# A recurrent layer, its FFN and a routed expert layer on one core: the scan side of three quads spread over nine FFN steps, raw x into the input products, two late groups, and ReLU first in the expert stage

## The chip, the cores and the metric

One core of one Trainium2 chip. The metric is device microseconds of one execution. A profiled execution has a span (first to last instruction in the trace) and its own time, a little longer.

## The reference

Input x has 16 sequences of 512 tokens with 128 features. Of every token:

```
xn = layernorm(x)
u  = rmsnorm(xn) * ssm_norm_w
h_t = lam * h_(t-1) + B_w u_t            (32 states, a scan over the 512 tokens of a sequence)
x1 = xn + C_w h + D_skip * u
z  = rmsnorm(x1) * ffn_norm_w
s  = x1 + w2 (silu(w1 z) * (w3 z))       (hidden width 344)
logits = xn Wg;  the two largest of 8 experts, their softmax weights rescaled to sum 1
y  = sum over the two experts of weight * (W2 relu(W1 xn + b1) + b2)      (hidden width 256)
out = x + s * silu(y)
```

All in float32. D_skip, the norm weights, b1 and b2 are not trivial.

## The kernel before

One program of five engine queues, each with an order written out by hand; semaphores tie them. A *group* g (0 to 15) is one sequence: 512 tokens, four tiles of 128. A *quad* is four groups. A token's row of `rows` has three blocks of 130 columns: the sum s (S0), x itself (X0) and u (U0), with token number and weights between them.

**Scan side of a quad.** Statistics per token on DVE (`stats`, `norm_factors`), powers on GpSimd (`a_pow`, `rstd_pow`, `norm_scales`: the factors a_all, shift, rstd, q, rrms), u = a*x + shift (`u_tiles`, ScalarE; groups 0 to 3 half on DVE). TensorE transposes u (`u_transpose`), ScalarE copies it (`u_T_copy`), TensorE multiplies by B and the router's weights (`in_product`), ScalarE copies both results (`in_copy`). Four groups' B products are transposed (`bu_transpose`) to 128 rows (4 groups x 32 states) by 512 tokens, DVE runs one scan of 512 columns, the states are split into a high and a low part (`hs_high`, `hs_low`), and TensorE makes four outputs (`state_output`, three matmuls each); `residual` adds them to v = (Dw + q)*u, which GpSimd makes in two products (`v_tiles`: factor L350, multiply L353).

**Routing.** DVE finds the top two (`route`), `route_gap` and `route_hot` make a one-hot row over 28 pairs of experts, `rank_products` count on TensorE, and `rank_rows`, `page_counting`, `places`, `next_pages` on DVE give every token its row in a table `slots` in DRAM (91 tiles of 128 rows, each tile of one pair; seven `pad` writes of 2.5 MB fill it first). `row_ends` (GpSimd) puts the weights into the row.

**FFN step i** (16 steps): TensorE makes hidden products of group i in three chunks (`hidden`, six matmuls each), ScalarE SiLU, DVE `gate_value`, and in step i + 1 `ffn_product` and `second_residual` (s_done). z of group i + 2 is prepared beside it: `square` on ScalarE, the power rz (`z_scale_factor`) on GpSimd, `z_scale` (z = x1*rz) on GpSimd for groups 0 to 7 (`POOL_ZS`) and on DVE after, `z_transpose`, `z_high`, `z_low`. The scan side of quad 1 stands in steps 0 to 2, of quad 2 in steps 2 to 4, of quad 3 in steps 4 to 6: in even steps four transposes and products, in odd steps scan and outputs.

**Scatters.** GpSimd sends finished groups to `slots` with indirect DMAs, one a tile (`scatter`, L401), by a table `SCATTERS` of steps. The last `LATE` = 3 groups send their rows before the sums are there (`scatter_before_sums`, L409) and the sums after the last step (`scatter_sums`, L421). SP loads the slots when all rows are there.

**Expert stage.** 91 tiles t: `x_transpose` for two tiles, `first_product` (8 matmul records), ReLU on ScalarE (`relu`, L670), `second_product` (8 records, whose weights are ReLU's output), DVE mixes, SiLU, GpSimd multiplies by the sum (`gated`, L474), DVE adds x, GpSimd stores by token number (`store`, L478). ScalarE also copies transposed x (`x_T_copy`, L663) and picks the two experts' W1 (`W1_pick`, L654). TensorE's order is: x_transpose (even t), first_product(t + 1), second_product(t).

## Time and profile before

| | |
|---|---|
| Time, median of 3 runs (lowest, highest) | 442.44 us (442.30, 443.69) |
| Profiled execution: time, span | 442.14 us, 440.4 us |
| Busy share of the span: TensorE, its weight loads, DVE, ScalarE, GpSimd | 84, 76, 65, 53, 72% |
| Chain that ended last: TensorE, GpSimd, issue, DVE, ScalarE | 43, 21, 13, 8, 7% |
| Costliest in it: second product into `state`, scatters L401, first product, second product into `ffn`, ReLU | 12, 10, 10, 9, 6% |
| GpSimd's multiply L474, store L478, mean | 477 ns, 1016 ns |
| Loads of W1_row0 and of b2 (512 KB each), issue to landing | 11.1 us, 4.2 us |
| Mean granted TensorE clock | 0.953 |

"L401" is line 401 of the kernel. PE is TensorE, PEld its weight loads, DVE VectorE, ACT ScalarE, POOL GpSimd, SP SyncE. In a row of the timeline stand start, duration, engine, line, operation and tiles, and in brackets the idle time of the engine before it and what ended it. Matmul records overlap: two that follow each other at once differ in their starts by less than a record lasts.

### The profile page before, as it was taken

How to read it: one execution, taken by the hardware profiler on the slowest of the kernel's cores; microseconds unless marked ns; L12 is line 12 of the kernel's file. 1: busy time of each engine (PE TensorE's matmuls, PEld its weight loads, DVE VectorE, ACT ScalarE, POOL GpSimd, SP SyncE). 2: the span in 40 equal slices, each digit the busy share in tenths (PEclk: the TensorE clock that was granted, in tenths of full speed). 3: DMA queues.
4: the chain of work that ended last, by engine and by line, in shares of the span. 5: the costliest groups of instructions: out<-in, count | busy, mean ns of one | idle time of the engine just before them, and what ended most of it. 6: DMA issues, size and time to landing. Idle time of an engine off the chain costs nothing.

```text
span 440.4 us, 9471 instructions
## 1 busy us (share of the span) xinstructions
PE 368.1 (84%) x2620; PEld 333.4 (76%) x2620; DVE 285.3 (65%) x1009; ACT 232.0 (53%) x683; POOL 315.4 (72%) x406
## 2 busy tenths in 40 slices
PE   0664878997998999899779999999999999999910
PEld 0563757885887788788569999999999999999900
DVE  5768599877877667465315666658766666677630
ACT  1532843755655255232226767667667676676600
POOL 3969575897798877877773577588677676676780
PEclk9998698998999999999969999999999999999975
DMA  7889999901211233253484244446545444333000
GB/s 208 230 239 350 332 355 339 328 14 73 110 38 39 109 147 128 111 175 147 151 247 102 64 128 128 126 118 173 142 125 140 122 116 126 96 98 82 3 1 0
DMA packets 59019, 63.38 MB, mean 144 GB/s; under 512 B 7698, under 2 KB 53998, under 8 KB 58967
## 3 DMA queue, kind: packets, MB, share of 16 engines
q1 hardware_dynamic: 50088, 44.76, 36.0%
q0 software_dynamic: 7392, 17.80, 11.2%
q8 instruction: 23, 0.38, 0.4%
q10 hardware_dynamic: 1488, 0.22, 0.3%
q14 instruction: 28, 0.23, 0.2%
HBM read 26.79 MB, written 37.71 MB: 146 GB/s over the span
## 4 chain that ended last, share of the span: by engine, by line
PE 43%; POOL 21%; issue 13%; DVE 8%; ACT 7%; DMA 3%; ACTq 2%; SPq 0%; POOLq 0%; DVEq 0%
PE state L1267 12%; POOL slots L401 10%; PE hid L1255 10%; PE ffn L1267 9%; ACT hid_T L670 6%; POOL slots L409 3%; POOL rz L376 2%; PE inp L1096 2%; DMA lam_raw<-n_L_attn_log_lambda_dram 1%; PE inp L1245 1%; PE turn L1245 1%; PE ffn L1160 1%; PE ffn L1123 1%; POOL rows L350 1%; DVE gate L861 1%
## 5 line engine op out<-in xcount | busy, mean ns | idle before, releaser
L478 POOL DMA_INDIRECT out_dram<-rows x91 | 92.5, 1016 | 45.3 <-DVE rows L1044 25.2
L1255 PE MATMUL hid<-x_T,W_pair 128*128 128x128 f32 x728 | 96.0, 275 | 0.0
L1255 PEld LDWEIGHTS hid<-x_T,W_pair 128*128 128x128 f32 x728 | 88.5, 192 | 0.0
L654 ACT ACTIVATE W_pair<-W_all 128x256 f32 x182 | 65.9, 420 | 0.0
L401 POOL DMA_INDIRECT slots<-rows,place_i x52 | 53.4, 1027 | 15.5 <-issue 15.5
L1267 PE MATMUL state<-W_all,hid_T 128*128 x368 | 53.1, 287 | 6.8 <-ACT hid_T L670 6.8
L670 ACT ACTIVATE hid_T<-hid 128x512 f32<-128x512 f32 x91 | 54.1, 595 | 5.9 <-PE hid L1255 5.9
L1267 PEld LDWEIGHTS state<-W_all,hid_T 128*128 128x128 f32 x368 | 44.5, 191 | 15.1 <-issue 15.0
L474 POOL TENSOR_TENSOR rows<-rows 128x128 f32<-128x128 f32 x91 | 43.3, 477 | 15.6 <-ACT rows L674 13.4
L563 ACT ACTIVATE gate<-hid 128x512 f32<-128x512 f32 (+1 forms) x48 | 28.1, 593 | 44.6 <-PE hid L1074 44.5
L1160 PE MATMUL ffn<-w2T,gate 128*128 128x128 f32 x372 | 48.1, 281 | 0.0
L1160 PEld LDWEIGHTS ffn<-w2T,gate 128*128 128x128 f32 x372 | 46.9, 198 | 1.3
L1267 PE MATMUL ffn<-W_all,hid_T 128*128 x360 | 47.5, 275 | 0.0
L1034 DVE SCALAR_TENSOR_TENSOR rows<-state,rows 128x128 f32<-128x128 f32 x46 | 16.1, 350 | 43.5 <-PE state L1267 27.9
L1267 PEld LDWEIGHTS ffn<-W_all,hid_T 128*128 128x128 f32 x360 | 43.8, 192 | 0.0
L861 DVE TENSOR_TENSOR gate<-hid,gate 128x512 f32<-128x512 f32 (+1 forms) x48 | 32.2, 684 | 13.6 <-PE hid L1074 8.9
L1044 DVE TENSOR_TENSOR rows<-rows 128x128 f32<-128x128 f32 x91 | 29.8, 329 | 9.2 <-POOL rows L474 9.1
L1023 DVE TENSOR_SCALAR rows<-W_row,rows 128x128 f32 x91 | 31.2, 343 | 4.4 <-DVE rows L1044 2.3
L1028 DVE SCALAR_TENSOR_TENSOR rows<-W_row,rows 128x128 f32<-128x128 f32 x91 | 33.2, 365 | 0.2 <-DVE rows L1023 0.2
L663 ACT ACTIVATE x_T<-turn 128x256 f32<-128x256 f32 x23 | 8.8, 383 | 35.3 <-PE turn L1245 35.3
L1072 PE MATMUL hid<-z_hi,w1T_hi 128*128 128x512 f32 (+1 forms) x48 | 21.1, 440 | 4.0 <-DVE gate L861 4.0
L663 ACT ACTIVATE x_T<-inp 128x256 f32<-128x256 f32 (+1 forms) x23 | 8.7, 379 | 29.1 <-PE inp L1245 29.1
(199 smaller groups left out, 756.4 us busy)
## 6 DMA issues: line engine op xcount, KB each, us to landing
slots<-pad_row SPq DMA_DIRECT2D x7, 2535.0 KB, 24.3
rows<-slots SPq DMA_DIRECT2D x91, 130.0 KB, 2.2
rows<-slots SPq DMA_DIRECT2D x91, 65.0 KB, 2.3
rows<-in_L_attn_x_dram SPq DMA_DIRECT2D x16, 256.0 KB, 10.8
out_dram<-rows POOLq DMA_INDIRECT x91, 2.3
W_all<-in_L_ffn_W_dram SPq DMA_DIRECT2D x2, 512.0 KB, 7.7
W_row<-in_L_ffn_W_dram SPq DMA_DIRECT2D x2, 512.0 KB, 11.1
slots<-rows,place_i POOLq DMA_INDIRECT x64, 3.7
```

Of the source, the lines that this page charges most:

```text
L401: nc.gpsimd.indirect_dma_start(slots.ap(), bass.IndirectOffsetOnAxis(ap=place_i[:, t:t + 1], axis=0), rows[:, t, :], None).then_inc(scatte ...
L474: nc.gpsimd.tensor_tensor(gated_of(t), row_of(t)[:, S0:S0 + D], silu_of(t), ALU.mult).then_inc(gated_done, 1)
L478: nc.gpsimd.indirect_dma_start(out_rows, bass.IndirectOffsetOnAxis(ap=row_of(t)[:, TOKEN:TOKEN + 1].bitcast(U32), axis=0), out_of(t), None ...
L654: made = nc.scalar.activation(W1_pair[t % W1_RING][:, k], W1_all[:, bass.ds(of[k], 1), :].rearrange("p o h -> p (o h)"), ACT.Copy)
L670: nc.scalar.activation(hid_T[t % 2][:], wide[t % 4][:], ACT.Relu).then_inc(relu_done, 1)
L861: nc.vector.tensor_tensor(gate[n % GATES][0:k, :], hid[n % 2 * 2 + 1][0:k, :], gate[n % GATES][0:k, :], ALU.mult).then_inc(gv_done, 1)
L1023: nc.vector.tensor_scalar(bias_of(t), b2_all[:, bass.ds(of[0], 1), :].rearrange("p o d -> p (o d)"), row_of(t)[:, S_LO:S_LO + 1], None, AL ...
L1028: nc.vector.scalar_tensor_tensor(bias_of(t), b2_all[:, bass.ds(of[1], 1), :].rearrange("p o d -> p (o d)"), row_of(t)[:, S_HI:S_HI + 1], b ...
L1044: nc.vector.tensor_tensor(out_of(t), gated_of(t), row_of(t)[:, X0:X0 + D], ALU.add).then_inc(out_done, 1)
L1160: made = pe.matmul(bank[:, j * D:(j + 1) * D], gate[n % GATES][0:k, of], w2T[0:k, f, :], start=(f == 0), stop=(f == FC - 1))
L1255: made = pe.matmul(wide[t % 4][:, c * P:(c + 1) * P], W[:, c * P:(c + 1) * P], x_T[:, t % 4, :], start=True, stop=True)
L1267: made = pe.matmul(moe[t % 2][:, k * D:(k + 1) * D], hid_T[t % 2][:, (k * HC + c) * P:(k * HC + c + 1) * P], W, start=(c == 0), stop=(c == ...
```

## The change

- **Layout of tokens.** x is loaded as "(p j) d": a partition holds four neighbouring tokens, 2 KB in one piece, where before a tile was 128 neighbouring tokens. The scan's input is therefore written with a step of four columns, and `hs_high` and `hs_low` turn the order by time back to the order by tile. The token numbers follow.
- **Raw x.** `u_transpose` takes x in place of u. The mean is taken out by the weights: in_w_flat = in_w - (column sum)/128, made by one matmul with ones and one DVE operation. The factor a comes in with the copies: `in_copy` has four ScalarE copies with scale and one for the logits (DVE with two products for groups 0 to 3), `route_gap` multiplies the gap by a for quads 1 to 3.
- **v.** The factor of groups 1 to 3 and 8 to 15 is made on ScalarE (`v_factors`, four operations), that of groups 0 and 4 to 7 stays on GpSimd.
- **z.** `POOL_ZS` = 4: z of groups 4 to 15 is made on DVE, in step g - 1, each after its own power on GpSimd (before: two powers of four groups each, of groups 8 to 15).
- **Order.** Groups 4 and 5 are transposed and multiplied before step 0; groups 6 and 7 in step 0, then two groups each in steps 2, 3, 4 and 6. Scans of quads 1 to 3 in steps 1, 5 and 8. Ranks in steps 1, 3, 6, 9. u, factors, v, squares and scatters by tables of steps. bu_tok, logits and bn have two halves.
- **Late groups.** `LATE` = 2; group 13 is sent whole in step 15.
- **W1_row0** is half as large; its second half is loaded after the pads and after the first `W1_shift` (step 9); the second shift is in step 10.
- **Expert stage.** `relu(t)` stands ahead of `x_T_copy`.

```diff
-POOL_ZS = 8
+POOL_ZS = 4
-LATE = 3
+LATE = 2
-    x_v = x.rearrange("b (j p) d -> b p j d", p=P)
+    x_v = x.rearrange("b (p j) d -> b p j d", p=P)
...
-        SCATTERS = {2: (0,), 3: (1, 2), 5: (3, 4), 6: (5,), 7: (13, 6), 8: (14, 7), 9: (15, 8), 10: (9,), 11: (10,), 12: (11,),
-                    13: (12,)}
+        SCATTERS = {4: (0,), 5: (1,), 6: (2,), 7: (4,), 8: (6,), 9: (7,), 10: (9,), 11: (14, 10), 12: (15, 11), 14: (12,), 15: (13,)}
+        MORE_SCATTERS = {6: (3,), 7: (5,), 9: (8,)}
+        FRONT = {0: 6, 2: 8, 3: 10, 4: 12, 6: 14}
+        SCAN = {1: 1, 5: 2, 8: 3}
+        U_STEPS = {0: (5, 6, 7), 1: (8,), 2: (9,), 3: (10,), 4: (11,), 5: (12, 13), 6: (14,), 7: (15,)}
+        FACTOR_STEPS = {1: (8,), 2: (9,), 3: (10,), 4: (11,), 5: (12,), 6: (13,), 7: (14, 15)}
+        V_STEPS = {0: (4, 5, 6, 7), 2: (8,), 3: (9,), 4: (10,), 5: (11,), 6: (12,), 7: (13,), 8: (14, 15)}
+        SQUARES = {0: (2,), 1: (3,), 2: (4,), 3: (5,), 4: (6,), 5: (7,), 6: (8,), 7: (9,), 8: (10,), 9: (11, 12), 10: (13, 14), 11: (15,)}
+        RANK_STEPS = {1: 0, 3: 1, 6: 2, 9: 3}
...
+            def load_W1_row0(k):
+                of = slice(k * E // 2, (k + 1) * E // 2)
+                if k:
+                    sp.wait_ge(W1_shifted, 1)
+                sp.dma_start(W1_row0[:], W1[of, 0:1, :].rearrange("e d h -> d e h")
...
             for i in range(B):                      (GpSimd)
...
+                for g in V_STEPS.get(i, ()):
+                    if i:
+                        v_tiles(g)
                 for g in SCATTERS.get(i, ()):
                     if g < ON_TIME:
                         scatter(g)
                     else:
                         scatter_before_sums(g)
+                for g in SQUARES.get(i, ()):
+                    z_scale_factor(g, 1, g)
+                if i + 2 < POOL_ZS:
+                    z_scale(i + 2)
...
+                for g in MORE_SCATTERS.get(i, ()):
+                    scatter(g)
+                if i in (1, 5, 6, 9):
+                    row_ends((1, 5, 6, 9).index(i))
...
             def in_copy(g):                         (ScalarE)
...
+                for j in range(TT):
+                    t = tile(g, j)
+                    nc.scalar.activation(bu_tok[:, g // 4 % 2, j, g % 4, :], sums[:, j, 0:NS], ACT.Copy, scale=a_all[:, t:t + 1])
+            def v_factors(g):
+                act.wait_ge(Dw_made, 1)
+                act.wait_ge(q_done, g // 4 + 1)
+                for j in range(TT):
+                    t = tile(g, j)
+                    made = nc.scalar.activation(rows[:, t, S0:S0 + D], Dw_row[:], ACT.Identity, bias=q[:, t:t + 1])
...
-                if t % 2 == 0 and 0 <= t // 2 + 1 and t + 2 < SLOT_TILES:
-                    x_T_copy(t // 2 + 1)
                 if 0 <= t < SLOT_TILES:
                     relu(t)
+                if t % 2 == 0 and t + 2 < SLOT_TILES:
+                    x_T_copy(t // 2 + 1)
...
+            def in_copy(g):                         (DVE, groups 0 to 3)
+                nc.vector.tensor_tensor(bu_tok[:, 0, :, g % 4, :], sums[:, :, 0:NS], scales.to_broadcast([P, TT, NS]), ALU.mult)
+                nc.vector.tensor_tensor(logits[:, g * TT:(g + 1) * TT, :], sums[:, :, NS:IN_W], scales.to_broadcast([P, TT, E]),
+                                        ALU.mult).then_inc(in_copied, 1)
...
             for i in range(B):                      (TensorE)
                 hidden(i, 0)
+                if i in SCAN:
+                    bu_transpose(SCAN[i])
+                if i - 1 in SCAN:
+                    state_output(SCAN[i - 1], 2)
                 hidden(i, 1)
+                if i - 1 in SCAN:
+                    state_output(SCAN[i - 1], 3)
                 if i:
                     ffn_product(i - 1, range(0, TT // 2))
+                if i in FRONT:
+                    u_transpose(FRONT[i])
+                if i + 1 < B:
                     z_transpose(i + 1)
                 if i:
                     ffn_product(i - 1, range(TT // 2, TT))
+                if i in FRONT:
+                    in_product(FRONT[i])
+                    u_transpose(FRONT[i] + 1)
+                if i in SCAN:
+                    state_output(SCAN[i], 0)
                 hidden(i, 2)
+                if i in FRONT:
+                    in_product(FRONT[i] + 1)
+                if i in SCAN:
+                    state_output(SCAN[i], 1)
+                if i in RANK_STEPS:
+                    pe.wait_ge(tables_made, 3)
+                    rank_products(RANK_STEPS[i], i - 1)
```

## Rows read from the trace of the kernel before

**Rows 1.** The page, slices of 11 us: GB/s that DMA moved.

```profile
GB/s 208 230 239 350 332 355 339 328 14 73 110 38 39 109 147 128 111 175 147 151 247 102 64 128 128 126 118 173 142 125 140 122 116 126 96 98 82 3 1 0
```

**Rows 2.** Busy time by stage (length; busy of each engine; granted clock, DMA share, GB/s).

```profile
46.60:140.40 93.80, 82.66 (x508) 71.39 (x507) 74.80 (x299) 55.46 (x190) 73.38 (x87) 0.94 0.54 177
...
140.40:217.10 76.70, 74.17 (x462) 63.36 (x460) 46.71 (x83) 27.82 (x73) 61.07 (x56) 1.00 0.38 138
...
230.70:418.50 187.80, 180.98 (x1521) 172.76 (x1519) 125.50 (x443) 128.31 (x356) 128.29 (x172) 1.00 0.42 111
```

**Rows 3.** Timeline of the start, several engines (start, duration, instruction, idle before).

```profile
10.89 2.97 POOL L326 TENSOR_TENSOR a_all<-var_rms,minus_half 128x16 f32<-128x16 f32 x1 [6.51 <-DVE var_rms L730]
...
13.31 0.55 ACT L568 ACTIVATE w1T_hi<-hid,ffn_col 128x344 fp32r<-128x344 f32 x1 [3.47 <-DMA lam_raw<-n_L_attn_log_lambda_dram]
...
29.26 1.22 DVE L832 TENSOR_TENSOR_SCAN hs<-lam,state 128x512 f32<-128x512 f32 x1 [3.56 <-PE state L1103]
...
37.63 0.69 DVE L844 TENSOR_TENSOR rows<-turn,rows 128x512 f32<-128x512 f32 x1
...
46.61 0.77 PE L1072 MATMUL hid<-z_hi,w1T_hi 128*128 128x512 f32 x1
```

**Rows 4.** Timeline of TensorE, FFN stage.

```profile
104.40 0.50 PE L1072 MATMUL state<-C_hi,hs_hi 128*128 128x512 f32 x1 [3.00 <-DVE hs_lo L837]
...
121.19 0.98 PE L1096 MATMUL inp<-in_w,u_T 128*128 128x40 f32 x8
...
137.43 2.30 PE L1123 MATMUL ffn<-one_hot,ones_r 128*128 128x448 f32 x16
...
170.82 0.48 PE L1072 MATMUL hid<-z_hi,w1T_hi 128*88 128x512 f32 x1
...
178.12 0.48 PE L1072 MATMUL hid<-z_hi,w1T_hi 128*88 128x512 f32 x1
```

**Rows 5.** Timeline of GpSimd, DVE and TensorE, second half of the FFN stage.

```profile
145.40 0.63 DVE L809 TENSOR_TENSOR hs<-hs,after_free 128x448 f32<-128x448 f32 x1
...
195.98 1.93 POOL L401 DMA_INDIRECT slots<-rows,place_i  x1 [0.30 <-issue]
...
196.40 0.68 DVE L850 TENSOR_TENSOR z<-rows,rz 128x512 f32<-128x512 f32 x1
...
215.62 0.96 POOL L401 DMA_INDIRECT slots<-rows,place_i  x1 [0.30 <-issue]
...
216.89 0.96 POOL L401 DMA_INDIRECT slots<-rows,place_i  x1 [0.30 <-issue]
...
216.73 0.39 PE L1074 MATMUL hid<-z_hi,w3T_lo 128*88 128x512 f32 x1
```

**Rows 6.** Timeline of TensorE, first expert products.

```profile
228.90 1.95 PE L1255 MATMUL hid<-x_T,W_pair 128*128 128x128 f32 x16
```

**Rows 7.** Timeline of one pair of tiles and the next one's start.

```profile
338.76 0.38 PE L1245 MATMUL inp<-ident,rows 128*128 128x128 f32 x2
...
339.18 0.38 ACT L663 ACTIVATE x_T<-inp 128x256 f32<-128x256 f32 x1 [1.33 <-PE inp L1245]
...
339.46 0.59 ACT L670 ACTIVATE hid_T<-hid 128x512 f32<-128x512 f32 x1
...
340.19 1.15 PE L1267 MATMUL state<-W_all,hid_T 128*128 x8 [0.16 <-ACT hid_T L670]
...
342.97 0.38 PE L1245 MATMUL turn<-ident,rows 128*128 128x128 f32 x2
```

**Rows 8.** Timeline of GpSimd's tail.

```profile
425.84 1.04 POOL L478 DMA_INDIRECT out_dram<-rows  x1 [0.17 <-issue]
```

**Rows 9.** GpSimd by line and form; timeline of DVE, step 11.

```profile
L353 POOL TENSOR_TENSOR rows<-rows 128x512 f32<-128x512 f32 x16 | 21.8, 1361 | 1.3
...
L376 POOL TENSOR_TENSOR rz<-msq,minus_half 128x4 f32<-128x4 f32 x8 | 8.2, 1022 | 0.7
...
184.19 0.69 DVE L850 TENSOR_TENSOR z<-rows,rz 128x512 f32<-128x512 f32 x1 [3.64 <-POOL rz L376]
```

More of the change, by code:

```diff
@@ L223, in states @@
         def states(k, j):
-            return turn if k == 0 and j % 2 == 1 else state
+            return (state, turn, inp, hid[0])[j] if k == 0 else state
         def z_ready(eng, g):
@@ L591, in _ @@
             made.then_inc(w2T_done, 1)
-            hs_high(0)
-            gap_to_tanh(0)
             square(0)
+            u_T_copy(4)
             square(1)
+            u_T_copy(5)
             z_high(0)
+            in_copy(4)
             u_tiles(4)
-            u_tiles(5)
-            z_high(1)
-            u_tiles(6)
-            u_tiles(7)
+            in_copy(5)
             for i in range(B):
-                quad = i // 2 + 1
-                even = i % 2 == 0 and quad < QUADS
-                odd = i % 2 == 1 and quad < QUADS
@@ L637, in _ @@
-                if odd and quad + 1 < QUADS:
-                    u_tiles(4 * quad + 6)
-                    u_tiles(4 * quad + 7)
-                if i == 4:
-                    square(7)
-                    square(8)
-                if i == 5:
-                    for g in range(9, 12):
-                        square(g)
-                if 7 <= i < 9:
-                    square(2 * i - 2)
-                    square(2 * i - 1)
+                if i in SCAN:
+                    hs_high(SCAN[i])
@@ L715, in norm_factors @@
                 of = tiles_of(k)
-                sums = [bn[:, of, i] for i in range(6)]
+                sums = [bn[:, tiles_of(k % 2), i] for i in range(6)]
                 dve.wait_ge(stats_done, 4 * k + 4)
@@ L905, in _ @@
             dve.wait_ge(dve_consts, 1)
-            for g in range(4):
-                stats(g)
-            norm_factors(0)
+            stats(0)
+            stats(1)
             dve.wait_ge(in_loaded, 16 * 3)
@@ new lines, in _ @@
+            in_copy(0)
+            in_copy(1)
+            u_tiles(0)
+            u_tiles(1)
+            in_copy(2)
+            u_tiles(2)
+            in_copy(3)
+            u_tiles(3)
+            scan(0)
+            stats(4)
+            hs_low(0)
+            for g in range(5, 8):
+                stats(g)
+            norm_factors(1)
+            for j in range(TT):
+                residual(0, j)
+            for i in range(2):
+                dve.wait_ge(ffn_hi, i + 1)
+                nc.vector.scalar_tensor_tensor(w13T_lo[i][:], hid[2 + i][:, 0:FF], ffn_col[:, 0:1], w13T_hi[i][:].bitcast(F32),
+                                               ALU.mult, ALU.subtract).then_inc(ffn_lo, 1)
@@ new lines, in _ @@
+            for g in range(8, 12):
+                stats(g)
+            z_low(0)
+            norm_factors(2)
+            route(0)
+            for i in range(B):
+                if i - 1 in RANK_STEPS:
+                    rank_rows(RANK_STEPS[i - 1])
+                gate_value(3 * i)
+                if i in SCAN:
+                    scan(SCAN[i])
+                if i - 1 in SCAN:
+                    residual(SCAN[i - 1], 2)
+                if POOL_ZS <= i + 1 < B:
+                    z_scale(i + 1)
+                gate_value(3 * i + 1)
+                if i in SCAN:
+                    hs_low(SCAN[i])
+                if i - 1 in SCAN:
+                    residual(SCAN[i - 1], 3)
+                if i == 0:
+                    route(1)
+                if i == 1:
+                    route_hot(0)
+                if i in (2, 4, 7, 10):
+                    page_counting((2, 4, 7, 10).index(i))
+                if i == 3:
+                    places(0)
+                if i == 6:
+                    next_pages(1)
+                    route(11)
+                if i == 8:
+                    next_pages(2)
+                if i == 9:
+                    route_gap(3)
+                    route_hot(3)
+                if i + 1 < B:
@@ L995, in _ @@
-                if i >= POOL_ZS - 2 and i + 2 < B:
-                    z_scale(i + 2)
-                if even:
-                    route(4 * quad + 2)
-                if odd:
-                    rank_rows(quad)
-                    residual(quad, 2)
-                    page_counting(quad)
-                if even:
-                    route(4 * quad + 3)
-                    route_gap(quad)
-                if i == 0:
+                    route(2)
+                if i == 1:
+                    stats(14)
+                    stats(15)
@@ L1095, in in_product @@
                     at = j * IN_W
-                    made = pe.matmul(inps(g)[:, at:at + IN_W], u_T[g % 2][:, j * P:(j + 1) * P], in_w[:], start=True, stop=True)
+                    made = pe.matmul(inps(g)[:, at:at + IN_W], u_T[g % 2][:, j * P:(j + 1) * P], in_w_flat[:], start=True, stop=True)
                 made.then_inc(in_mm, 1)
```

416 lines of the change are left out of this document (194 added, 222 removed).

## The prediction

> **What bounds the kernel now.** I read the page's busy shares and its slices first (table above; the DMA slices are [rows 1]), then busy time by stage [rows 2], then single instructions in order of time. The reader is to see in [rows 2] that the program is stages with different limits: a start (0 to 46.6 us), FFN steps 0 to 5 (93.8 us, TensorE busy 82.7), FFN steps 6 to 15 (76.7 us, 74.2 busy), a hand-over of 13.6 us, the expert stage (187.8 us, 181.0 busy) and a tail of 21.9 us with almost no TensorE.
>
> Start: GpSimd's a_all ends at 13.9, the scan starts at 29.26, the last residual ends at 38.3, and the first FFN product starts at 46.6 [rows 3]. FFN: a step without scan work takes 7.30 us (178.12 - 170.82) [rows 4]. Around the hand-over two queues end together: TensorE's last hidden product ends at 217.1 and GpSimd's last whole-row scatter starts at 216.89; scatters stand 1.265 us apart [rows 5]. So shortening TensorE's work alone gives nothing here, both must come forward. TensorE then waits for the slots to be written and loaded, and the first expert product starts at 228.90, 12.0 us after the last scatter's start [rows 6].
>
> Expert stage: one pair of tiles takes 342.97 - 338.76 = 4.21 us. Its pieces, by starts: transposes 0.22, a first product that takes 1.21 until the even second product starts, that one 0.99, then 0.89 and 0.89 for the next first and second product; eight matmuls need 0.89 (the rows show the pair's start, the even second product, and the next pair). The even second product, at 340.19, stands behind ReLU, and ReLU (339.46) behind the copy of x (339.18), which needs this pair's transposes, though ReLU's input was ready at 338.04 [rows 7].
>
> **The change part by part.** The sum is made against the profiled execution, 442.14 us (span 440.4 and 1.74 around it), 0.3 under the median of 442.44.
>
> *ReLU first.* In even tiles ReLU can start at 338.1 and end by 338.7, a microsecond before the 339.87 at which TensorE reaches the second product. That takes out 0.32 of waiting, and 0.10 because the weights of that product (the ReLU's output) can again be loaded beside the matmul before it (the wait written beside it is only 0.16 us, since matmul ends overlap). A pair becomes 4 x 0.89 + 0.22 = 3.78. Next in line is ScalarE: from ReLU's start, 0.48 + 0.28 + 0.72 for ReLU, the copy and the weight pick [rows 7], done about 1.4 us into the pair where the first product of the next pair needs it at 2.0: slack 0.4. GpSimd's gate multiply and store take about 1.70 us a tile when nothing holds them, as in the tail (1.04, 0.17 before it [rows 8], and a multiply of 0.48), 3.40 a pair, under 3.78. I take 3.80: 45 pairs give 171.0 for 187.8, a gain of 16.8. Bounds: nothing (another wait takes the place at once) and 18 (3.77). It isn't negative: the copy, moved 0.5 us back, is wanted 1.9 us later.
>
> *Start.* Products of raw x wait for x and in_w_flat, not for a_all; their scaling is in the copies, DVE's for groups 0 to 3. These can't start before a_all (13.9), nor before C_lo: DVE passes it first, and it needs the small loads, landed at 13.3, then tanh, four ScalarE copies and four DVE operations, at 16.5 [rows 3]. From there: four in_copies with u_tiles between, products 2 and 3 behind the first two copies, ends about 21; bu_transpose 1.1; scan 22.1 to 23.3 (before 29.3 to 30.5); hs_high and hs_low 1.3 with one stats between; twelve state matmuls at 0.43 from 25.0, done at 30.3; residuals done at 31.3 (before 38.3). GpSimd's v multiplies wait for factors made on ScalarE and end at 28.3, so they hold nothing. Squares, rz, z and its transpose, high and low part follow as before (8.3 us from the last residual to the first hidden product). That is 39.6; one step is shorter (row_ends and norm_scales are no longer ahead of rz, about 1.5). First hidden product at 38: 8.6 earlier. Bounds 3 (DVE's stats of groups 8 to 11 or the copy of u_T held up) and 10.
>
> *FFN stage on TensorE.* Fifteen steps of 7.30 and one of 4.2, 2.5 for each pair of front groups (a product takes 0.98 at its longest, 0.82 by starts, transposes 0.44), 3.2 for each scan quad (bu_transpose 0.4 and twelve matmuls at 0.23), 2.3 for each rank product [rows 4], 1.9 for matmuls at half the clock's pace at first: 149.5 before, against 170.5 measured (46.6 to 217.1), so 21 us of stalls, almost all in steps 0 to 5 [rows 2]. After: two groups are done ahead of step 0, so 147.0. Spread over nine steps, the three waits for hs_low remain (they were 1.0, 3.0 and 1.4, the longest is in [rows 4]); I take 12 us of stalls in all. End at 38 + 147 + 12 = 197. DVE, with four more z products of 0.68 [rows 5] and a fourth in_copy form, has about 93 us in steps 1 to 10 where TensorE has 102, ScalarE about 9 to 10 a step: near, but covered; without that cover each is worth up to 1 us a step. A new wait: W1_row0 has half the size, so its second half is loaded (SP, behind seven pad writes) only when DVE has shifted the first, in step 9, and DVE waits for it in step 10. Before, such a load took 11.1 us beside others, and b2's broadcast of like size 4.2 (table above); about 5 us lie between. Queued behind it on DVE is a gate product and so TensorE. I take 0 on the end, since GpSimd is later; 6 at most.
>
> *GpSimd's queue.* This one I expect to set the end. From the first scatter on it has 63 x 1.265 = 79.7 [rows 5], v multiplies of groups 11 to 15 at 1.28 undisturbed (1.36 on average) [rows 9] 6.4, ten msq and pow pairs at 1.3 each (a pow of four columns alone is 1.02) 13.0 [rows 9], rstd and norm of quad 3 with 3.8, row ends 3.8: 106.7. Gone to ScalarE and DVE: eight v factors of about 1.05 and four z products. Long scatters come on top: seven of them from 152.9 on were longer than 0.96, by 6.4 us in all, one is shown in [rows 5]; I take 10. The first scatter needs place 0 (step 3 on DVE) and the pads: DMA falls quiet at about 87 (eight slices of 11 us end at 88) [rows 1]. So the last scatter starts near 87 + 117 = 204, 13 earlier. Bounds: 194 (no long ones) and 213. LATE from 3 to 2 puts group 13's rows into the queue whole and takes out four scatters of sums after the last: these end near 215 instead of 233, beside TensorE's start of the expert stage, which doesn't wait for them; on the path it's nothing.
>
> A long scatter at 195.98 (1.93 for 0.96) has DVE's z product, two inputs in SBUF, at 196.40 inside it; but DVE's 145.40 and 146.06, also two inputs in SBUF, leave the scatters around them at 0.96 [rows 5]. The Trainium skill (SBUF, State Buffer, "Who interferes with whom") says that a DVE instruction with two SBUF inputs contends with any GpSimd instruction that reads SBUF, and that one fully blocks. By the rule every one of 12 z products, 2 W1 shifts and 9 place operations (0.68, 1.2, 0.62) would delay the queue, some 16 us for my 10, an end 6 later; the trace agrees for part of them only.
>
> *Sum.* First expert product at 204 + 12 = 216 (228.9 before), 13 earlier; expert stage 16.8 shorter; tail the same 21.9, stores one behind the other [rows 8]. 442.1 - 13 - 16.8 = 412.3, so 412. By its own bounds it lies between 404 and 420.
>
> **The rivals.** (1) *Expert stage limited by something else*, ScalarE's pick or GpSimd's cycle of the first 20 tiles: half the gain, 442.1 - 13 - 8.4 = 420.7. For: ScalarE has 2.8 us issued in a pair of 3.8; against: the 0.4 slack. (2) *The hand-over doesn't come forward*: GpSimd, already without idle time from 153 on, waits for squares or row ends in steps 4 to 9: 442.1 - 16.8 = 425.3. (3) *Queue free of long scatters and waits*: hand-over 22 earlier, pair 3.78: 442.1 - 22 - 17.6 = 402.5. (4) *Slower*: rz of each group 4 to 15 is now a single product behind one or two scatter groups of 4 x 1.265 = 5.06 in GpSimd's queue, and DVE's z, with it TensorE's z transpose, waits in program order. Place: DVE z_scale in steps 3 to 14. Before, two such waits stood on DVE, 3.4 and 3.64 [rows 9]. If all 12 groups cost TensorE a scatter group more, 61 us: its end goes to 258, the first expert product to 264, 35 later, and 442.1 + 35 - 16.8 = 460. It decides from 43 us of such stalls, 9 of 12 groups. Against it: rz is asked for a step ahead, and GpSimd's idle steps 0 to 3 give a lead. (5) *No effect*, 442: the waits sit elsewhere than the profile says.
>
> **How the numbers follow.** Forecast 0.52 (412), (1) 0.13 (420.7), (2) 0.12 (425.3), (3) 0.12 (402.5), (4) 0.08 (460), (5) 0.03 (442). Leaving out (4), (5) and the edges of (2) and (3): range 399 to 427. Under 0.3% (1.3 us) a measurement tells nothing from no change. Faster 0.89, same 0.03, slower 0.08.
>
> **What would show it.** Right: scan at 22 to 23, first hidden product at 37 to 40; the pair period 3.8 and no wait for hid_T before the even second product; GpSimd without idle time until a last scatter near 204, TensorE's last hidden product before it. Wrong: a period of 4 or more with a wait for the weight pick or x_T; DVE waiting for rz in most steps; first scatter later than 95; DVE waiting for W1_row0 in step 10; clock below full in the expert stage.

## The result and the profile of the changed kernel

The changed kernel takes 429.1 us (median of 4 runs, 428.88 to 429.48) for 442.4: ratio 0.9697, 95% interval 0.9674 to 0.9719. It is 13.3 us faster where 30 were forecast, outside the range of 399 to 427. Of the forecast's two gains the expert stage came almost in full (16.7 us for 16.8) and the hand-over not at all, which is rival (2), 425.3. Another 3.8 us went besides: the first expert product came 3.1 us later than before, and most of the rest is a tail of 22.4 us for 21.9.

Busy time by stage of the changed kernel (us; busy and count of each engine; granted clock; DMA share), to be put beside [rows 2]:

```profile
42.30:140.00 97.70, 88.58 (x552) 76.37 (x553) 74.22 (x316) 67.05 (x232) 63.66 (x83) 0.96 0.55 186
140.00:215.00 75.00, 66.84 (x397) 56.67 (x395) 50.91 (x123) 29.16 (x93) 60.59 (x67) 0.95 0.36 127
215.00:231.90 16.90, 5.76 (x28) 4.93 (x29) 1.11 (x2) 1.60 (x5) 8.66 (x10) 0.60 0.65 206
233.90:405.00 171.10, 170.35 (x1524) 169.94 (x1524) 131.56 (x445) 133.99 (x357) 127.52 (x173) 1.00 0.46 122
```

The last row is the expert stage, 171.1 us for 187.8, in which TensorE waits once, for 0.8 us. The third is the hand-over, from the last hidden product to the first expert product: 16.9 us with TensorE busy for 5.8, where the same stretch took 11.8 us before (217.1 to 228.9; the 13.6 of the prediction runs on to 230.7, the first second product). The FFN stage begins 4.3 us earlier than before and ends 2.1 earlier.

One pair of tiles, TensorE and ScalarE, answers to [rows 7]:

```profile
328.09 0.60 ACT L682 ACTIVATE hid_T<-hid 128x512 f32<-128x512 f32 x1 [0.27 <-PE hid L1315]
...
328.78 0.38 PE L1305 MATMUL turn<-ident,rows 128*128 128x128 f32 x2
...
329.20 0.38 ACT L675 ACTIVATE x_T<-turn 128x256 f32<-128x256 f32 x1 [0.52 <-PE turn L1305]
...
329.89 1.06 PE L1327 MATMUL state<-W_all,hid_T 128*128 x8
...
332.57 0.38 PE L1305 MATMUL inp<-ident,rows 128*128 128x128 f32 x2
```

ReLU now starts at 328.09, 1.1 us ahead of the copy of x (329.20). The even second product (329.89) has no wait and takes 1.06 for 1.15. The pair takes 332.57 - 328.78 = 3.79 us.

GpSimd ahead of its first scatter, and the page work on DVE that this scatter needs:

```profile
81.90 0.20 POOL L397 TENSOR_SCALAR msq<-square_of 128x4 f32<-128x4 f32 x1 [9.45 <-ACT squares L581]
...
88.89 0.18 DVE L839 CAST place_i<-place 128x16 uint32<-128x16 f32 x1
...
93.54 0.20 POOL L397 TENSOR_SCALAR msq<-square_of 128x4 f32<-128x4 f32 x1 [8.34 <-ACT squares L581]
93.82 1.01 POOL L399 TENSOR_TENSOR rz<-msq,minus_half 128x4 f32<-128x4 f32 x1
94.80 2.90 POOL L344 TENSOR_TENSOR a_all<-var_rms,minus_half 128x16 f32<-128x16 f32 x1
97.78 0.22 POOL L346 TENSOR_TENSOR shift<-minus_mean,a_all 128x16 f32<-128x16 f32 x1
97.96 1.28 POOL L377 TENSOR_TENSOR rows<-rows 128x512 f32<-128x512 f32 x1
99.42 1.23 POOL L424 DMA_INDIRECT slots<-rows,place_i  x1 [0.18 <-issue]
```

The places were ready at 89.1. But in program order a scale factor that waits for squares until 93.5, its pow, a pow of 16 columns (a_all) and a v product stood ahead of the scatter, so it started at 99.4.

The hand-over, TensorE and GpSimd, answers to [rows 5, 6]:

```profile
214.60 0.39 PE L1137 MATMUL hid<-z_hi,w3T_lo 128*88 128x512 f32 x1
...
219.97 0.96 POOL L424 DMA_INDIRECT slots<-rows,place_i  x1 [0.30 <-issue]
...
225.06 0.90 PE L1305 MATMUL turn<-ident,rows 128*128 128x128 f32 x2 [10.07 <-DMA rows<-slots]
226.92 1.07 PE L1305 MATMUL inp<-ident,rows 128*128 128x128 f32 x2 [0.95 <-DMA rows<-slots]
227.78 2.77 PE L1223 MATMUL state<-w2T,gate 128*128 128x128 f32 x12
230.34 1.79 PE L1223 MATMUL ffn<-w2T,gate 128*128 128x128 f32 x12
231.98 1.95 PE L1315 MATMUL hid<-x_T,W_pair 128*128 128x128 f32 x16
```

The last whole-row scatter starts at 219.97, 3.1 later than before. Traces of one order differ by up to 1 us here: it starts at 219.0 to 220.0 in three traces with the changed kernel's GpSimd order and at 216.1 to 216.9 in five with the old one. TensorE, done at 215.0, waits 10.1 us for rows, and only behind the transposes come the last FFN products, 4.2 us. The distance from last scatter to first expert product is 12.0 us, as before.

### The profile page after: what moved, and what is told of

Its sections match the earlier page's. It is cut to its first block, busy times and chain, and to the rows that moved or that the text cites. A ratio compares the mean times of both kernels' runs of the same rounds, so it can differ in the third digit from the quotient of the medians.

```text
span 427.4 us, 9549 instructions
## 1 busy us (share of the span) xinstructions
PE 359.7 (84%) x2622; PEld 332.2 (78%) x2622; DVE 292.1 (68%) x1025; ACT 254.6 (60%) x755; POOL 297.9 (70%) x399
## 4 chain that ended last, share of the span: by engine, by line
PE 58%; POOL 15%; issue 10%; ACT 5%; DVE 5%; DMA 1%; ACTq 1%; SPq 0%; POOLq 0%; DVEq 0%
PE hid L1315 18%; PE ffn L1327 9%; PE state L1327 9%; POOL slots L424 8%; PE ffn L1223 4%; PE inp L1159 3%; PE hid L1135 2%; PE hid L1136 2%; PE hid L1137 2%; POOL slots L432 2%; POOL rz L399 2%; PE state L1148 1%; ACT rows L533 1%; PE inp L1305 1%; POOL out_dram L499 1%
## 5 line engine op out<-in xcount | busy, mean ns | idle before, releaser
L424 POOL DMA_INDIRECT slots<-rows,place_i x56 | 57.2, 1021 | 15.8 <-issue 15.6
L666 ACT ACTIVATE W_pair<-W_all 128x256 f32 x182 | 64.8, 408 | 0.0
L886 DVE TENSOR_TENSOR gate<-hid,gate 128x512 f32<-128x512 f32 (+1 forms) x48 | 32.9, 685 | 23.3 <-PE hid L1137 13.3
L1327 PE MATMUL state<-W_all,hid_T 128*128 x368 | 48.8, 276 | 0.0
L1327 PEld LDWEIGHTS ffn<-W_all,hid_T 128*128 128x128 f32 x360 | 43.8, 192 | 0.9 <-issue 0.9
L1086 DVE TENSOR_SCALAR rows<-W_row,rows 128x128 f32 x91 | 35.1, 386 | 4.0 <-DVE rows L1107 2.3
L1091 DVE SCALAR_TENSOR_TENSOR rows<-W_row,rows 128x128 f32<-128x128 f32 x91 | 35.4, 389 | 0.5 <-DVE rows L1086 0.2
L377 POOL TENSOR_TENSOR rows<-rows 128x512 f32<-128x512 f32 x16 | 20.9, 1311 | 7.1 <-ACT rows L560 6.7
L397 POOL TENSOR_SCALAR msq<-square_of 128x4 f32<-128x4 f32 x16 | 3.9, 244 | 27.9 <-ACT squares L581 27.2
L533 ACT ACTIVATE rows<-rows,shift,a_all 128x128 f32<-128x128 f32 x56 | 23.0, 490 | 0.0
```

The lines of the kernel that those rows point to most:

```text
L424: nc.gpsimd.indirect_dma_start(slots.ap(), bass.IndirectOffsetOnAxis(ap=place_i[:, t:t + 1], axis=0), rows[:, t, :], None).then_inc(scatte ...
L666: made = nc.scalar.activation(W1_pair[t % W1_RING][:, k], W1_all[:, bass.ds(of[k], 1), :].rearrange("p o h -> p (o h)"), ACT.Copy)
L886: nc.vector.tensor_tensor(gate[n % GATES][0:k, :], hid[n % 2 * 2 + 1][0:k, :], gate[n % GATES][0:k, :], ALU.mult).then_inc(gv_done, 1)
L1086: nc.vector.tensor_scalar(bias_of(t), b2_all[:, bass.ds(of[0], 1), :].rearrange("p o d -> p (o d)"), row_of(t)[:, S_LO:S_LO + 1], None, AL ...
L1091: nc.vector.scalar_tensor_tensor(bias_of(t), b2_all[:, bass.ds(of[1], 1), :].rearrange("p o d -> p (o d)"), row_of(t)[:, S_HI:S_HI + 1], b ...
L1327: made = pe.matmul(moe[t % 2][:, k * D:(k + 1) * D], hid_T[t % 2][:, (k * HC + c) * P:(k * HC + c + 1) * P], W, start=(c == 0), stop=(c == ...
```

## The experiments

There are five groups of runs. Each had a chip of its own and its own runs of the kernel before (443.0, 443.2, 441.8, 442.7 and 443.1 us). The changed kernel was not run again in them, so a difference from its 429.1 also carries what the chips differ by; for the kernel before that is up to 1.4 us. The names in quotation marks, and "both", "quad 3 early", "page later" and "fifth group earlier", are those under which the texts below speak of a run.

**Which half of the change gives what.** "ReLU alone" is the kernel before with this edit, "old order" the changed kernel with its reverse:

```
-                if t % 2 == 0 and 0 <= t // 2 + 1 and t + 2 < SLOT_TILES:
-                    x_T_copy(t // 2 + 1)
                 if 0 <= t < SLOT_TILES:
                     relu(t)
+                if t % 2 == 0 and 0 <= t // 2 + 1 and t + 2 < SLOT_TILES:
+                    x_T_copy(t // 2 + 1)
```

> The kernel before with only the expert stage's order changed: ReLU ahead of the copy of x in even tiles. Theory (the whole gain of the change, 13.3 us, is the ReLU order, and the new front loses 3 us at the hand-over): the expert stage goes from 187.8 to 171.1 us, the hand-over stays where it was, 442.4 - 16.7 = 425.7 us, 3.4 under the changed kernel's 429.1. Rival (the new front also gives something, and the order alone gives less): 429 to 434 us, pair period above 3.85.

Measured: 425.6 us (425.01 to 426.06), ratio 0.9601 (0.9575 to 0.9627); first expert product at 229.4. From the first second product to the last it is 170.7 us, as in the changed kernel.

> The changed kernel with the old order in the expert stage (copy of x ahead of ReLU). Theory: the new front alone makes the program slower, since the last whole-row scatter starts 3.1 us later than before: 429.1 + 16.7 = 445.8 us. Rival (the front brings a gain of its own through the earlier start and fewer sums scatters after it): 438 to 442 us.

Measured: 446.1 us (445.19 to 446.7), ratio 1.0066 (1.0041 to 1.0091); last scatter at 219.3. Both came as the theory had them. Everything but the two swapped blocks, a few hundred changed lines, costs 3 us. The swap alone beats the changed kernel by 3.5, and the intervals of the two ratios, each against the kernel before on its own chip, don't touch.

**Does GpSimd's queue set the hand-over?** One run lengthens it, one takes stalls out of TensorE and leaves the queue its work:

```
+                if i == 13:
+                    for n in range(5):
+                        nc.gpsimd.tensor_tensor(spare[:, n], rstd[:, 0:TT], minus_half[:, 0:TT], ALU.pow)
```

> The changed kernel with five extra pow instructions of four columns (1.04 us each in its trace) into a spare tile, on GpSimd ahead of group 12's scatters, where TensorE needs nothing more of GpSimd. Theory (GpSimd's queue sets the hand-over, no idle time from 132 us on): everything from there on is 5.2 us later, 434.3 us. Rival (TensorE's last hidden product at 215, or the loads of slots, set it): under 1 us, 429 to 430 us.

Measured: 434.1 us (433.14 to 436.66); last scatter at 224.6, 4.6 later, first expert product at 236.7, 4.7 later. TensorE waited 14.3 us for rows, from 215.4 on. Nothing that TensorE needs was changed, and 5.2 us more in the queue came out as 4.7 at the first expert product: the queue sets it.

```
-        SCATTERS = {..., 7: (4,), 8: (6,), ...}
-        MORE_SCATTERS = {6: (3,), 7: (5,), 9: (8,)}
+        SCATTERS = {..., 8: (5,), ...}
+        MORE_SCATTERS = {6: (3,), 7: (4,), 8: (6,), 9: (8,)}
```

> The changed kernel with the same work on GpSimd in another order: group 4's scatters behind the ninth group's scale factor, group 5's behind the v products of groups 14 and 15, group 6's behind the tenth factor. That takes out TensorE's two stalls of 4.4 and 2.4 us in step 8. Theory (GpSimd's queue sets the hand-over): TensorE's last hidden product about 5 us earlier, near 210, the last scatter where it was (219 to 220), time 429 us within 1. Rival (TensorE's stalls set it): 4 to 7 us faster, 422 to 425 us.

Measured: 427.7 us (426.19 to 427.87), last scatter 219.0, 1.0 earlier. The time lies just outside both forecasts. TensorE ended only 1.4 us earlier: the waits of 4.4 and 2.4 us became 2.1 and 1.4, and this run's first hidden product came at 43.8, 1.5 us later than the changed kernel's. Half of the stalls stayed and the start moved, so this is a weak test of TensorE; that the queue decides rests on the run above.

**Starting the queue earlier, and the products behind the wait.** Four runs: "early scatters" (the first edit); "FFN ahead" (the second) on the changed kernel; "both"; and "FFN ahead" on the kernel with ReLU alone.

```
-        SCATTERS = {4: (0,), 5: (1,), 6: (2,), 7: (4,), 8: (6,), ...}
-        MORE_SCATTERS = {6: (3,), 7: (5,), 9: (8,)}
+        SCATTERS = {3: (0,), 4: (1,), 5: (2,), 6: (3,), 8: (5,), ...}
+        MORE_SCATTERS = {6: (4,), 8: (6,), 9: (8,)}
...
-            x_transpose(0)
-            x_transpose(1)
             ffn_product(B - 1, range(0, TT // 2))
             ffn_product(B - 1, range(TT // 2, TT))
+            x_transpose(0)
+            x_transpose(1)
```

> The changed kernel with group 0's scatters at the head of step 3 (ahead of the sixth group's scale factor, which waits for squares until 93.5 us), groups 1, 2, 3 and 4 a step or half a step earlier, and the order of the run with the stalls out for groups 5 and 6. Theory (the term of the prediction that failed is the queue's start: 99.4 for 87): place 0 is ready at 89.1, the first scatter starts at 89 to 90 and fills 4.6 us of a wait; the last one starts up to 5 us earlier, 424 us. Rival (the queue is paced by TensorE's and ScalarE's steps: later waits for squares, now 2.4 and 3.1 us, grow by what was gained): last scatter at 218 to 220, 427 to 429 us.

Measured: 425.8 us (423.26 to 426.54). First scatter at 91.5, 7.9 earlier; last at 216.5, only 3.5 earlier.

> The changed kernel with TensorE's last FFN products ahead of the first transposes of expert rows. In its trace TensorE waits 10.1 us for the rows, then does the transposes and then 4.2 us of these products (227.8 to 232.0), and GpSimd waits 5.8 us for their residual. Theory (the hand-over is a chain of GpSimd's queue, loads, transposes): the products fit into the wait, first expert product about 4 us earlier, 425 us. Rival (the x_T copies, weight pick or the sums' loads then hold the first tiles): under 1 us, 428 to 429 us.

Measured: 426.1 us (425.38 to 426.81). TensorE's rows:

```profile
217.31 1.50 PE L1223 MATMUL ffn<-w2T,gate 128*128 128x128 f32 x12
223.81 0.47 PE L1305 MATMUL turn<-ident,rows 128*128 128x128 f32 x1 [4.99 <-DMA rows<-slots]
...
227.12 3.60 PE L1315 MATMUL hid<-x_T,W_pair 128*128 128x128 f32 x16
```

The products are out of the path and the expert products start 4.9 us earlier, 1.0 of which is the last scatter's (219.0 in this run). But the first 16 now take 3.60 for 1.95. They are the first matmuls behind the wait and run at the lower of the two clocks (granted clock 0.50 from 227.1 to 230.0, which is 1.2 GHz). In the changed kernel the FFN products paid this price (0.62 from 227.8 to 232.0). Net 3.0.

> The early scatters and the last FFN products ahead of the transposes together. Theory: the two gains add, 5 and 4 us: 420 us, the last hidden product at 210 to 213 and TensorE still waiting for rows. Rival (TensorE's end takes over once GpSimd's queue is shorter, or the early scatters give nothing): 424 to 425 us.

Measured: 423.1 us (419.75 to 424.51); last scatter at 214.0 in the profiled run, which was the fastest of the four. Within this spread the gains add, 6.0 for 3.3 and 3.0.

> The kernel before with ReLU first and with the last FFN products ahead of the transposes, nothing else. In the run with ReLU alone TensorE waits 5.0 us for rows and the products take 4.9 (224.25 to 229.1). Theory: last hidden product ends at 217.6, the gate follows 1.2 us later, the products end at 223.5, the rows are there at 224: 4 to 4.5 us gained, 421.5 us, faster than the changed kernel with the same edit by 3.5. Rival (the products end too late for the rows): 423 to 425 us.

Measured: 421.2 us (419.75 to 422.53), ratio 0.9507 (0.9456 to 0.9557). As expected: two edits of four moved lines in the kernel before do more than the whole change. Here the price behind the wait isn't always paid. The two edits were run three times, and in their traces the first 16 expert matmuls take 3.65, 3.13 and 2.11 us; the granted clock was 0.61 from 224.9 to 229.3 in the first and 1.00 from 224.0 to 228.0 in the last, whose execution was 2.4 us shorter (420.1 for 422.5).

**Plain copies of the scan.** This kernel leaves out the reordering of the scan's output.

> The changed kernel with the high and low part of the scan taken in plain order instead of from time order to tile order (this leaves out the reordering of the scan's output, so the state products use wrong rows). In the changed kernel's trace the reordering copies take 1.11 us on ScalarE and 1.07 on DVE, in the kernel before the plain ones took 0.63 and 0.68. Theory (the stride of four columns costs it): 0.63 and 0.68 again, first hidden product about 0.9 us earlier than 42.3, the end unmoved, 429 us within 1. Rival (they are longer because they run beside other work): 1.0 to 1.1 still.

Measured: 427.9 us (one run); 0.63 on ScalarE and 0.69 on DVE, the first state product 2.75 us after the scan's start for 3.61, first hidden product at 41.9. The stride costs it. That the end stays where it was isn't borne out: the last scatter starts at 217.6, 1.5 to 2.4 us earlier than in the three traces with the same GpSimd order, and the time is 1.2 us under 429.1. One run can't say more.

**Emptying the queue behind its first scatter.**

```
                 if i == 1:
+                    norm_factors(3)
                     route(4)
...
-                if i == 4:
+                if i == 2:
                     a_pow(3)
+                    rstd_pow(3)
+                    norm_scales(3)
...
-                if i == 4:
-                    rstd_pow(3)
-                    norm_scales(3)
...
                 if i == 3:
                     next_pages(0)
-                    norm_factors(3)
```

> The run with early scatters and the last FFN products ahead, and also DVE's norm_factors(3) in step 1 instead of 3 and GpSimd's two pow of 16 columns and the norm scales of quad 3 (2.9 + 2.9 + 1.6 = 7.4 us) in step 2, inside a wait for squares of 9.5 us, instead of in step 4 behind the first scatter. Theory (GpSimd's queue after its first scatter sets the hand-over): last scatter 5 to 7 us earlier than 214.0, then TensorE's last FFN product (about 217) is close, time 416 to 418 us. Rival (GpSimd then waits longer for squares or for second residuals in the later steps, the queue being paced by TensorE): 421 to 423 us.

Measured: 425.3 us (424.82 to 427.01), last scatter 218.8. The theory fell, and not by the rival alone. DVE, TensorE and GpSimd in the run with both edits, steps 5 and 6:

```profile
120.34 0.17 DVE L839 CAST place_i<-place 128x16 uint32<-128x16 f32 x1
...
121.03 0.68 DVE L869 TENSOR_TENSOR rows<-state,rows 128x512 f32<-128x512 f32 x1
...
121.76 0.50 PE L1135 MATMUL state<-C_hi,hs_hi 128*128 128x512 f32 x1 [1.62 <-DVE rows L869]
...
131.95 0.20 POOL L397 TENSOR_SCALAR msq<-square_of 128x4 f32<-128x4 f32 x1 [3.06 <-ACT squares L581]
```

and with quad 3 early:

```profile
120.93 1.26 POOL L377 TENSOR_TENSOR rows<-rows 128x512 f32<-128x512 f32 x1
121.22 0.99 DVE L838 CAST place_i<-place 128x16 uint32<-128x16 f32 x1
...
122.73 0.67 DVE L868 TENSOR_TENSOR rows<-state,rows 128x512 f32<-128x512 f32 x1
...
123.46 0.80 PE L1134 MATMUL state<-C_hi,hs_hi 128*128 128x512 f32 x1 [2.42 <-DVE rows L868]
...
136.66 0.20 POOL L397 TENSOR_SCALAR msq<-square_of 128x4 f32<-128x4 f32 x1 [9.29 <-ACT squares L580]
```

GpSimd, now earlier, has its v product beside DVE's cast, which is held up until the product ends (0.99 for 0.17). The residual comes late, and TensorE waits 2.42 us for 1.62. Its next matmuls stand 0.43 apart for 0.23: from 123.5 to 127.0 the granted clock is 0.50, and 1.00 in the run with both edits. GpSimd's wait for the ninth group's squares ends 4.7 us later. From there to the last scatter it is 82.1 us in one run and 82.2 in the other.

**What fixes the last scatter.** Three runs on one chip: the cast moved out of the way ("page later"), then group 4's scatters put into the wait ("fifth group earlier"), and the run with both edits again.

```
-                if i == 5:
-                    places(1)
                 if i == 6:
+                    places(1)
                     next_pages(1)
...
-        SCATTERS = {..., 6: (3,), 8: (5,), ...}
-        MORE_SCATTERS = {6: (4,), 8: (6,), 9: (8,)}
+        SCATTERS = {..., 6: (3, 4), 8: (5,), ...}
+        MORE_SCATTERS = {8: (6,), 9: (8,)}
```

> The run with quad 3 early, and DVE's places(1) moved from the end of step 5 to step 6, behind the residual that TensorE's last state product of quad 2 waits for. In the run with quad 3 early that residual came at 122.73, behind a cast of place numbers that took 0.99 us for 0.17 beside a v product on GpSimd; TensorE waited 2.42 us instead of 1.62, the following matmuls stood 0.43 apart instead of 0.23, and GpSimd's wait for the ninth group's squares ended at 136.7 instead of 132.0. Theory (that chain moved the whole queue, whose work behind this wait is fixed: 82.1 us to the last scatter in both runs): no wait in step 6, the squares at 131 to 132, last scatter at 213 to 214, 419 to 421 us. Rival (the queue lost its lead in another way): 424 us and more.

Measured: 422.2 us (420.6 to 424.59). Last scatter 214.8, squares at 131.8; the wait of 2.42 is 0.78. The chain was as read; the time came 1 us above.

> As the run with the page step later, and group 4's four scatters moved ahead of the ninth group's scale factor, into the wait for its squares. Theory (last scatter = end of that wait + the work behind it, now 82.1 - 5.1 = 77.0): last scatter at 209 to 211, first expert product at 217 to 219, 416 to 418 us. Rival (the scatters delay the factor and TensorE stalls, or TensorE's last FFN product, about 217, takes over): 420 us and more.

Measured: 422.0 us (420.78 to 422.52), last scatter 215.0 for the 209 to 211 of the theory: the wait only moved on.

```profile
142.27 0.29 POOL L397 TENSOR_SCALAR msq<-square_of 128x4 f32<-128x4 f32 x1 [6.29 <-ACT squares L580]
152.99 0.20 POOL L397 TENSOR_SCALAR msq<-square_of 128x4 f32<-128x4 f32 x1 [1.45 <-ACT squares L580]
```

> The run with early scatters and last FFN products ahead once more, on the same chip as the two others: 423 us, as before. It tells whether differences of 3 us between these runs are the kernels' or the chips'.

Measured: 423.0 us (421.9 to 423.83). Last wait for squares until, and last scatter from, in the profiled runs: early scatters 154.7, 216.5; both 152.1, 214.0; again 154.4, 216.1; quad 3 early 156.8, 218.8; page later 152.6, 214.8; fifth group earlier 153.0, 215.0. The distance is 61.8 to 62.2 each time. What was done earlier in the queue only lengthened a wait. (The changed kernel itself has no wait at that place. Its last long one ends at 131.7, 88.2 us ahead of its last scatter, with one of 0.8 at 168.6.)

The last edit of the queue, "ahead of the last waits":

```
-        SCATTERS = {..., 6: (3, 4), 8: (5,), 9: (7,), ...}
-        MORE_SCATTERS = {8: (6,), 9: (8,)}
+        SCATTERS = {..., 6: (3, 4), 7: (5,), 8: (6,), 9: (7, 8), ...}
+        MORE_SCATTERS = {}
```

> As the run with the fifth group earlier, and groups 5, 6 and 8 each scattered ahead of the scale factor that stood before them (steps 7, 8 and 9), so one group's scatters (5.1 us) fewer stand behind each of GpSimd's last waits for squares. In the last three traces the last scatter started 61.8 to 62.2 us after the last such wait ended (152.1 to 154.4). Theory (last scatter = end of the last wait for squares + the work behind it): 209 to 212, first expert product at 216 to 218, and TensorE's pause before it 1 to 4 us instead of 6.5 and 1, 415 to 418 us. Rival (another wait, for group 11's squares or for a second residual, takes its place, or the later scale factors stall TensorE): last scatter at 214 or later, 420 us and more.

Measured: 421.2 us (420.65 to 421.69), ratio 0.9508 (0.9485 to 0.9531); last scatter 212.8. The last scatter followed, by 2.2 us for a group's 5.1, and stayed above the 209 to 212 of the theory, since waits for second residuals, the mechanism of its rival, took part of it:

```profile
162.50 0.95 POOL L424 DMA_INDIRECT slots<-rows,place_i  x1 [2.82 <-DVE rows L893]
...
173.62 1.29 POOL L424 DMA_INDIRECT slots<-rows,place_i  x1 [1.36 <-DVE rows L893]
```

> The kernel before with ReLU first and the last FFN products ahead of the transposes once more, to stand beside the run with quad 3 early on one chip: 421 us. Both theories expect it; if it comes out under the other, the new front is not worth its changes.

> The kernel before with ReLU first and the last FFN products ahead, on the same chip as the run above: 421 us. Both theories expect it.

Measured: 421.3 (420.55 to 422.91) and 422.4 us (420.12 to 423.06). The second ran beside the run ahead of the last waits, ratio 0.9540 (0.9517 to 0.9564) for 0.9508 (0.9485 to 0.9531). So the re-tuned new front and the old one with ReLU first and the products ahead can't be told apart; both beat the changed kernel by 7 to 8 us.

## Why the prediction was wrong, step by step

*ReLU first: right.* 3.79 us a pair for 3.80, stage 171.1 for 171.0; ReLU alone gave 16.8 us against 442.4 and 17.4 against its own chip's 443.0. The slack of ScalarE held.

*Start: right in its mechanism, half in its size.* First hidden product at 42.3 for 38 (46.6 before). The rows that answer to [rows 3]:

```profile
11.24 2.93 POOL L344 TENSOR_TENSOR a_all<-var_rms,minus_half 128x16 f32<-128x16 f32 x1 [6.63 <-DVE var_rms L742]
...
24.06 1.22 DVE L856 TENSOR_TENSOR_SCAN hs<-lam,state 128x512 f32<-128x512 f32 x1 [0.70 <-PE state L1166]
25.32 1.11 ACT L571 ACTIVATE hs_hi<-hs 128x512 fp32r<-128x512 f32 x1 [4.88 <-DVE hs L856]
26.46 1.07 DVE L861 TENSOR_TENSOR hs_lo<-hs,hs_hi 128x512 fp32r<-128x512 f32 x1 [0.41 <-ACT hs_hi L571]
...
33.63 0.68 DVE L869 TENSOR_TENSOR rows<-hid,rows 128x512 f32<-128x512 f32 x1
...
42.29 0.77 PE L1135 MATMUL hid<-z_hi,w1T_hi 128*128 128x512 f32 x1
```

The scan came 2.0 late, the copies of its result took 0.9 more (costed as before, though the change makes them read with a stride), and in_product(5), ahead of the first hidden product, waited for a copy. The prediction's sum lets this term reach only TensorE's end, but GpSimd's waits for squares hang on TensorE's steps. In six traces with the changed kernel's order up to there, the wait for squares that stands ahead of the first scatter ended 50.4 to 51.6 us after the first hidden product, wherever this stood between 41.9 and 43.8. So some 4.3 of the 12.4 us by which the first scatter was late (below) are the start's. This is an estimate from those distances; no run moved the start alone by so much.

*FFN stage on TensorE: mis-sized; its end decides nothing.* 172.7 us (42.3 to 215.0) for 159. Its waits come to 17 us for 12:

```profile
63.12 0.50 PE L1135 MATMUL state<-C_hi,hs_hi 128*128 128x512 f32 x1 [3.49 <-DVE hs_lo L861]
...
148.29 0.63 PE L1195 MATMUL turn<-ident,z 128*128 128x128 f32 x4 [4.42 <-DVE z L875]
...
156.36 0.80 PE L1135 MATMUL state<-C_hi,hs_hi 128*128 128x512 f32 x1 [2.42 <-DVE rows L869]
```

The second is rival (4) in one step of twelve: DVE's z waited 2.2 us for a scale factor that GpSimd began at 146.4, behind group 4's scatters. The remaining 8 us are matmul time, part of it at the lower clock, as behind these waits (granted clock 0.71 between 150 and 160 us). They were there before the change: by [rows 2] TensorE was busy for 82.7 + 74.2 = 156.8 us of that stage, 7 more than the 149.5 of the prediction's sum, which called them stalls (21 us, where the rows leave 13.7 without work). So the waits didn't fall from 21 to 12, they grew from 13.7 to 17.3. For W1_row0's second half DVE waited 0.45 us in step 10, and TensorE 0.3 for the gate product behind it: 0 on the end, as taken.

*GpSimd's queue: the step that failed.* "The first scatter needs place 0 (step 3 on DVE) and the pads", near 87: it started at 99.4, 12.4 later. I had asked what the scatter needs and not what stands ahead of it in the queue. The kernel before could have shown it. Its first places were there at 63.0 and DMA fell quiet at 87, yet its first scatter stood behind v products until 100.9:

```profile
62.50 0.51 DVE L815 CAST place_i<-place 128x16 uint32<-128x16 f32 x1
...
100.93 1.60 POOL L401 DMA_INDIRECT slots<-rows,place_i  x1 [0.18 <-issue]
```

Then the sum has no waiting from the first scatter on. Work and issue gaps came to 114.3 us for 117 (the long whole-row scatters 4 us for 10, the rest of the work some 3.5 more than costed), but 6.3 us of waits for squares came on top. 12.4 + 6.3 - 2.7 = 16.0, which is 219.97 - 204. Against the kernel before, the queue starts 1.5 us earlier and takes 120.6 us for 116.0 from first to last scatter. Of these 4.6 us, 4.4 are waits for squares, 6.3 for 1.9; less the 1.5, they are the loss of 3.1 us at the hand-over.

GpSimd's largest groups between first and last scatter (busy and mean; idle before them and what ended it):

```profile
L424 POOL DMA_INDIRECT slots<-rows,place_i x55 | 56.2, 1023 | 15.5 <-issue 15.3
L399 POOL TENSOR_TENSOR rz<-msq,minus_half 128x4 f32<-128x4 f32 x10 | 10.4, 1043 | 0.8
L432 POOL DMA_INDIRECT slots<-rows,place_i x8 | 8.2, 1027 | 2.2 <-issue 2.2
L377 POOL TENSOR_TENSOR rows<-rows 128x512 f32<-128x512 f32 x5 | 6.4, 1284 | 0.0
L351 POOL TENSOR_TENSOR rstd<-var_eps,minus_half 128x16 f32<-128x16 f32 x1 | 2.9, 2888 | 0.0
L397 POOL TENSOR_SCALAR msq<-square_of 128x4 f32<-128x4 f32 x10 | 2.7, 274 | 6.8 <-ACT squares L581 6.3
```

The queue accounts for the forecast's miss at the first expert product, 232.0 for 216; 429.1 - 412.3 = 16.8 is the miss in all.

A smaller number for the first scatter would have been wrong too: with the start at 91.5 the last came 3.5 earlier, not 7.9. The sum "start + work" holds only for a queue that doesn't wait. This one waits for squares, whose time TensorE's steps set (up to 131.7 us in the changed kernel, up to some 153 to 157 once its scatters start earlier), and in the last run for DVE's residuals after that. What should have stood in the sum is the last wait and the work behind it.

*The long scatters.* 64 whole-row scatters took 65.4 us, 4.0 over 0.96 each, with 10 of the 12 z products on DVE in that stretch. The prediction doubted the Trainium skill's rule (SBUF, State Buffer, "Who interferes with whom") for indirect DMAs where it lets every two-input product cost the queue, and that was right in direction: 16 us by the rule so applied, 10 taken, 4 found. Where the DVE instruction had started first, the trace agrees:

```profile
171.91 0.68 DVE L875 TENSOR_TENSOR z<-rows,rz 128x512 f32<-128x512 f32 x1
172.01 1.52 POOL L424 DMA_INDIRECT slots<-rows,place_i  x1 [0.18 <-issue]
```

The five scatters of 1.28 to 1.52 us from 147.6 on all began inside such an instruction and ended 0.83 to 0.95 us after it, while a scatter from 195.49, inside which a z product began at 195.70, took 0.96. (The 1.93 of [rows 5], with z beginning inside it, doesn't fit this pattern and stays open.) For GpSimd's products the rule holds: the same section of the Trainium skill says that a cast can take the shared ports and that the later instruction is fully blocked, and the trace agrees (0.99 us for 0.17 beside the v product, which had started first).

*The other rivals.* (1) and (3) asked for a pair of 4 or a clean queue, and neither came; (5), no effect, lies outside the interval. (2) named the mechanism, that GpSimd "waits for squares or row ends in steps 4 to 9", and had 0.12.

Not settled: which part of TensorE's FFN matmul time above 147 is clock and which is order, and how much of the queue's loss an earlier first hidden product would give back.

## What to carry to other kernels

For an engine that works off a queue in program order, its end is the end of its last wait plus the work behind that wait. Costing it from the first instruction's operands, or moving work ahead of earlier waits, gives back only what the last wait lets through. Read such a queue in the kernel before first: there the scatter already stood behind other work, with its operands long ready. Before reworking a large part, run the small edit beside it alone: here two swapped blocks carried the whole gain and hid a loss of 3 us. And look for work that stands behind a long wait without needing it, as the last FFN products did.

## What the runs showed of the hardware

- A copy of a 128x512 float32 tile that reads with a step of four columns took 1.11 us on ScalarE, and a subtraction with one input read so 1.07 on DVE; the plain ones took 0.63 and 0.69 in the same place.
- A DVE cast of 16 columns took 0.99 us for 0.17 beside a GpSimd product of two SBUF tiles. TensorE then waited 2.42 us for 1.62, its granted clock behind the wait was 0.50 for 1.00, and this 0.8 us became 4.7.
- An indirect DMA's issue took 0.96 us on GpSimd; begun while a DVE product of two SBUF tiles was under way, it took up to 1.52 in the changed kernel.
- After TensorE's pause at the hand-over (5.0 us waited in the run with FFN ahead) the first 16 expert matmuls took 3.60 us at a granted clock of 0.50; where FFN products came between, 1.95. Of three traces of one kernel (ReLU first, products ahead) two paid this price (3.65 and 3.13 us) and one did not (2.11, clock 1.00).
